# Nine late gathers per two tiles in place of eight, in a top-k memory attention kernel

**Trace summary.** The page is one execution under the profiler, slowest core; times in us unless marked ns, Lnnn a source line. Parts: engine busy times, 40 slices in busy tenths (PEclk is TensorE's granted clock), DMA queues, the critical chain, the costliest instruction groups (busy, mean ns, idle before and its releaser), DMA issues.

```text
span 10140.5 us, 159994 instructions
## 1 busy us (share of the span) xinstructions
PE 5109.8 (50%) x18400; PEld 3823.4 (38%) x18400; DVE 7117.2 (70%) x32144; ACT 1806.0 (18%) x5568; POOL 7516.2 (74%) x7945
## 2 busy tenths in 40 slices
PE   6554454554545445454444445445454454554545
PEld 3333343333333333333333333333333343433333
DVE  5776767767667667677677677676776776767767
ACT  3111111111111111111111111111111111111111
POOL 2777777777777777777777777777777777777776
PEclk8776766767767677676777777677677676767767
DMA  2333333333333333333333333333333333333333
GB/s 59 111 110 110 110 110 110 110 111 110 110 110 110 111 110 110 110 110 110 110 110 110 110 110 110 110 110 110 110 110 110 110 111 110 110 110 110 110 110 102
DMA packets 476317, 1101.30 MB, mean 109 GB/s; under 512 B 162352, under 2 KB 220336, under 8 KB 475056
## 3 DMA queue, kind: packets, MB, share of 16 engines
q0 software_dynamic: 380928, 1040.70, 35.9%
q1 hardware_dynamic: 73616, 38.31, 1.5%
q10 hardware_dynamic: 20640, 11.58, 0.5%
HBM read 1085.74 MB, written 4.19 MB: 107 GB/s over the span
## 4 chain that ended last, share of the span: by engine, by line
POOL 73%; issue 24%; PE 1%; DVE 1%; ACTq 0%; POOLq 0%; ACT 0%; DMA 0%; DVEq 0%
POOL big L338 73%; PE bank L537 0%; ACTq L243 0%; PE bank L564 0%; PE bank L548 0%; POOLq L332 0%; PE bank L607 0%; DMA big<-table,row_index 0%; DMA keys_sb<-keys_t 0%; POOLq L335 0%; POOLq L333 0%; PE bank L511 0%; ACT big L386 0%; PE bank L519 0%; DVE h_stats L726 0%
## 5 line engine op out<-in xcount | busy, mean ns | idle before, releaser
L338 POOL DMA_INDIRECT big<-table,row_index x7936 | 7515.0, 947 | 2604.0 <-issue 2602.1
L607 PE MATMUL bank<-big,diags 128*128 128x256 f32 x8192 | 3123.5, 547 | 3861.0 <-DMA big<-table,row_index 3758.1
L607 PEld LDWEIGHTS bank<-big,diags 128*128 128x128 f32 x8192 | 2227.5, 286 | 4556.3 <-issue 3398.7
L867 DVE SCALAR_TENSOR_TENSOR bank<-big,weight,bank 128x256 f32<-128x256 f32 x3072 | 1504.5, 490 | 107.9
L947 DVE TENSOR_TENSOR bank<-bank,causal 128x128 f32<-128x128 f32 x512 | 152.3, 297 | 1323.7 <-PE bank L617 1323.3
L485 ACT ACTIVATE probs_t<-bank 128x512 f32<-128x512 f32 (+3 forms) x512 | 223.5, 437 | 4207.2 <-PE bank L632 3522.5
L473 ACT ACTIVATE probs<-bank,neg_max 128x512 f32<-128x512 f32 (+3 forms) x512 | 269.7, 527 | 2381.2 <-issue 1987.6
L852 DVE TENSOR_TENSOR diags<-bank,weight 128x1024 f32<-128x1024 f32 x513 | 619.7, 1208 | 53.7 <-issue 53.7
L648 PE MATMUL bank<-probs_t,v_store 128*128 128x128 f32 x2560 | 439.3, 309 | 254.2 <-ACT probs_t L485 254.1
L648 PEld LDWEIGHTS bank<-probs_t,v_store 128*128 128x128 f32 x2560 | 419.6, 221 | 329.2 <-ACT probs_t L485 298.0
L632 PE MATMUL bank<-ident,probs 128*128 128x128 f32 x1280 | 277.2, 322 | 492.8 <-DVE probs L942 492.6
(11 more groups left out here) (125 smaller groups left out, 7763.1 us busy)
## 6 DMA issues: line engine op xcount, KB each, us to landing
big<-table SPq DMA_DIRECT2D x22528, 1.0 KB
big<-table ACTq DMA_DIRECT2D x10240, 1.0 KB
big<-table,row_index POOLq DMA_INDIRECT x7936, 2.9
x_in<-x SPq DMA_DIRECT2D x67, 64.0 KB
v_store<-x SPq DMA_DIRECT2D x16, 256.0 KB, 2.7
out<-result SPq DMA_DIRECT2D x64, 64.0 KB
k_store<-adj SPq DMA_DIRECT2D x1, 1024.0 KB, 11.5
diags<-wqpk_t ACTq DMA_DIRECT2D x1, 512.0 KB, 8.1
```

Source lines behind the costliest of these rows:

```text
L338: pool.indirect_dma_start(out=rows[:, h % RING, k, :], out_offset=None, in_=table, in_offset=bass.IndirectOffsetOnAxis(ap=row_index[:, h, ...
L607: mm(ps_kv[:, 0:2 * P], diags[:, c % 2, k, :], rows[:, (c % HEADS) % RING, DVE_ROWS + k, :], start=(k == 0), stop=False)
L867: own.add(v.scalar_tensor_tensor(out=ps_part[:, 0:2 * P], in0=rows[:, r, k, :], scalar=weight[:, h, k:k + 1], in1=ps_part[:, 0:2 * P], op0 ...
```

**Old kernel.**

| what | value |
|---|---|
| median of 3 runs | 10143.44 us (10140.73 to 10144.58) |
| profiled execution, own time | 10142.58 us |
| its span | 10140.5 us |
| POOL busy | 7516.2 us (74%) |
| DVE busy | 7117.2 us (70%) |
| PE busy | 5109.8 us (50%) |
| ACT busy | 1806.0 us (18%) |
| chain that ended last | POOL 73%, issue 24% |
| DMA engines, mean rate | 109 GB/s |

**Reference program.**

```python
q = (x @ Wq).reshape(b, n, HEADS, DIM) * DIM ** (-0.5)
kv_scores, indices = _pk(x, Wq_pk, pk_keys)     # product keys: softmax of 16 scores and 16 row numbers
ind = indices + offsets[None, None, :, None]    # offsets = head * NUM_KV
k = jnp.einsum('bnhk,bnhkd->bnhd', kv_scores, keys_table[ind])
v = jnp.einsum('bnhk,bnhkd->bnhd', kv_scores, values_table[ind])
sim = jnp.einsum('bihd,bjhd->bhij', q, k)
...
attn = jax.nn.softmax(sim, axis=-1)             # causal
out = jnp.einsum('bhij,bjhd->bhid', attn, v)
out = out.transpose(0, 2, 1, 3).reshape(b, n, HEADS * DIM)
return out @ Wo
```

**Modification.** Late gathers go by units of two tiles (16 units, `PERIOD`) in place of heads: units 1, 3, 5, 7, 8, 10, 12, 14 and 15 of each 16 leave out the sixteenth gather. SP copies 80 rows of each in place of 88, ACT 48 in two pieces of 24 in place of 40. ACT's pieces all stand at one place of its loop, after the exponential, by a table (`ACT_PLAN`: for each unit of the loop, how far ahead, first row, rows); the pieces of the next batch's unit 1 are issued in the batch before, and those of the first unit 1 ahead of the loop. Three buffers hold the lines of row numbers in place of four. SP's loop runs over pairs of tiles.

```diff
-LATE_HEADS = (1, 3, 5, 7)
-SP_ROWS = 88
-ACT_ROWS = ((88, 20), (108, 20))
+PERIOD = 16
+LATE_UNITS = (1, 3, 5, 7, 8, 10, 12, 14, 15)
+LATE_BUFFERS = 3
+SP_ROWS = 80
+ACT_PLAN = {0: [(3, 80, 24)], 1: [(3, 104, 24)], 2: [(5, 80, 24)], 3: [(5, 104, 24)], 4: [(7, 80, 24)],
+            5: [(7, 104, 24), (8, 80, 24)], 6: [(8, 104, 24)], 7: [(10, 80, 24)], 8: [(10, 104, 24)],
+            9: [(12, 80, 24)], 10: [(12, 104, 24)], 11: [(14, 80, 24)], 12: [(14, 104, 24)], 13: [(15, 80, 24)],
+            14: [(15, 104, 24), (17, 80, 24)], 15: [(17, 104, 24)]}
...
+def is_late(u):
+
+    return u % PERIOD in LATE_UNITS
...
+def late_buffer(u):
+
+    return LATE_UNITS.index(u % PERIOD) % LATE_BUFFERS
...
-            with pool.Fori(0, BATCH * TILES) as t:
-                for h in range(HEADS):
-                    s = t * HEADS + h
+            with pool.Fori(0, BATCH * UNITS // PERIOD) as period:
+                for u in range(PERIOD):
+                    h, s = u % HEADS, period * PERIOD + u
...
-                        for k in range(first, last - (last == TOPK and h in LATE_HEADS)):
+                        for k in range(first, last - (last == TOPK and is_late(u))):
...
-            def fetch_late_rows(b, c, part):
-
-                first, count = ACT_ROWS[part]
-                for u in range(UNITS):
-                    if u % HEADS in LATE_HEADS and c == max(u - (PREP_AHEAD - 1), 0) + part:
-                        act.wait_ge(late_index_ready, late_count(b * TILES + u // HEADS, u % HEADS))
-                        act.sem_inc(act_gate, 1)
-                        fetch_rows(act, u % HEADS, first, count)
+            def fetch_late_rows(b, c):
+
+                for ahead, first, count in ACT_PLAN[c % PERIOD]:
+                    u = c // PERIOD * PERIOD + ahead
+                    act.wait_ge(late_index_ready, late_count(b, u))
+                    act.sem_inc(act_gate, 1)
+                    fetch_rows(act, u, first, count)
...
+            act.wait_ge(late_index_ready, 1)
+            for c in range(PERIOD):
+                for ahead, first, count in ACT_PLAN[c]:
+                    if ahead == PERIOD + 1:
+                        fetch_rows(act, 1, first, count)
...
-                        fetch_late_rows(b, c, 1)
...
-                        fetch_late_rows(b, c, 0)
+                        fetch_late_rows(b, c)
...
+            act.wait_ge(late_rows_in[1], 16 * (P - SP_ROWS))
```

More of the change, by code:

```diff
@@ L62, with late_count @@
 LOW_BITS = 15
-def late_count(t, h):
-    return t * len(LATE_HEADS) + LATE_HEADS.index(h) + 1
+def is_late(u):
+    return u % PERIOD in LATE_UNITS
+def late_count(b, u):
+    periods, first = b * (UNITS // PERIOD) + u // PERIOD, u % PERIOD
+    return periods * len(LATE_UNITS) + LATE_UNITS.index(first) + 1
+def late_buffer(u):
+    return LATE_UNITS.index(u % PERIOD) % LATE_BUFFERS
 class Chain:
@@ L171, in build @@
         late_column = sb("late_column", [P, 1])
-        late_index = sb("late_index", [1, len(LATE_HEADS), P], i32)
+        late_index = sb("late_index", [1, LATE_BUFFERS, P], i32)
         weight = sb("weight", [P, HEADS, TOPK])
@@ L220, in build @@
             sem(n) for n in ("late_column_made", "late_turned", "late_index_ready"))
-        late_rows_in = {h: sem(f"late_rows_in{h}") for h in LATE_HEADS}
+        late_rows_in = {h: sem(f"late_rows_in{h}") for h in sorted({u % HEADS for u in LATE_UNITS})}
         combined, kv_ready, kq_mm, kq_ready = sem("combined"), sem("kv_ready"), sem("kq_mm"), sem("kq_ready")
@@ L233, in build, with fetch_rows @@
         ps_late = bank[0][0:1, 2 * NUM_KEYS:2 * NUM_KEYS + P]
-        def fetch_rows(eng, h, first, count):
+        def fetch_rows(eng, u, first, count):
             _, at = nc.values_load_multi_w_load_instructions(
-                late_index[:, LATE_HEADS.index(h), first:first + count], engines=[eng.engine],
+                late_index[:, late_buffer(u), first:first + count], engines=[eng.engine],
                 min_val=0, max_val=(HEADS * NUM_KV - 1) * ROW_BYTES,
@@ L242, in fetch_rows @@
                 p = first + i
-                eng.dma_start(rows[p:p + 1, h % RING, LATE, :].bitcast(mybir.dt.uint8),
-                              table_bytes[bass.ds(at[i], ROW_BYTES)].unsqueeze(0)).then_inc(late_rows_in[h], 16)
+                eng.dma_start(rows[p:p + 1, u % RING, LATE, :].bitcast(mybir.dt.uint8),
+                              table_bytes[bass.ds(at[i], ROW_BYTES)].unsqueeze(0)).then_inc(late_rows_in[u % HEADS], 16)
         block = ctx.enter_context(nc.Block())
@@ L268, in _, with fetch_late_rows @@
             sp.dma_start(x_in[:, 0, :], x_tiles[2]).then_inc(x_in_ready[0], 16)
-            def fetch_late_rows(t, h):
-                if h not in LATE_HEADS:
+            def fetch_late_rows(t, late, u):
+                if not is_late(u):
                     return
-                sp.wait_ge(late_index_ready, late_count(t, h))
+                sp.wait_ge(late_index_ready, late)
                 sp.sem_inc(sp_gate, 1)
-                sp.wait_ge(combined, t * HEADS + h + 1)
+                sp.wait_ge(combined, t * HEADS + u % HEADS + 1)
                 sp.sem_inc(sp_gate, 1)
                 for first in range(0, SP_ROWS, SP_LOAD):
-                    fetch_rows(sp, h, first, min(SP_LOAD, SP_ROWS - first))
+                    fetch_rows(sp, u, first, min(SP_LOAD, SP_ROWS - first))
             def store_result(t, half):
@@ L291, in load_x_in, with one_tile @@
                              ).then_inc(x_in_ready[j], 16)
-            def one_tile(t, i):
+            def one_tile(t, late, i, first=False):
                 for h in range(HEADS):
-                    fetch_late_rows(t, h)
-                    if h == 1:
-                        store_result(t - 1, i)
+                    u = i * HEADS + h
+                    fetch_late_rows(t, late + late_count(0, u) if is_late(u) else 0, u)
+                    if h == 1 and not first:
+                        store_result(t - 1, 1 - i)
                     if h == 4:
-                        result_landed(t - 1)
-                        load_x_in(t, i)
-            for h in range(HEADS):
[L303 to L306, removed]
-                for i in range(2):
[L308 to L312, removed]
+                        if not first:
+                            result_landed(t - 1)
+                        load_x_in(t, 1 - i)
+            per_pair = late_count(0, 2 * HEADS + LATE_UNITS[0]) - 1
+            one_tile(0, 0, 0, first=True)
+            one_tile(1, 0, 1)
+            with sp.Fori(0, BATCH * TILES // 2 - 1) as t2:
+                for i in range(2):
+                    one_tile(t2 * 2 + 2 + i, (t2 + 1) * per_pair, i)
+            store_result(BATCH * TILES - 1, 1)
+            result_landed(BATCH * TILES - 1)
             for j in range(2):
@@ L578, in score, with turn_late_index @@
                    fold[:, h, :, :].rearrange("p s k -> p (s k)"), start=True, stop=True).then_inc(scores_mm, 1)
-            def turn_late_index(t, h):
-                if h in LATE_HEADS:
-                    pe.wait_ge(late_column_made, late_count(t, h))
+            def turn_late_index(b, u):
+                if is_late(u):
+                    pe.wait_ge(late_column_made, late_count(b, u))
                     nc.tensor.transpose(ps_late, late_column[:, :], ident[:, :]).then_inc(late_turned, 1)
@@ L600, in _ @@
                     turn_late_index(0, u - 2)
-                    if u - 2 in LATE_HEADS:
+                    if is_late(u - 2):
                         pe.wait_ge(late_index_ready, late_count(0, u - 2))
@@ L618, in _ @@
                            start=True, stop=True).then_inc(sim_ready, 1)
-                        turn_late_index(b * TILES + (c + PREP_AHEAD - 1) // HEADS, (c + PREP_AHEAD - 1) % HEADS)
+                        turn_late_index(b, c + PREP_AHEAD - 1)
                     if c < UNITS:
@@ L635, in _ @@
                     if c < UNITS:
-                        gathers = GROUPS[2][1] - GROUPS[2][0] - (h in LATE_HEADS)
-                        pe.wait_ge(rows_in[2][h], (b * TILES + ti + 1) * (16 * gathers))
+                        gathers = GROUPS[2][1] - GROUPS[2][0] - is_late(c)
+                        of_head = [GROUPS[2][1] - GROUPS[2][0] - is_late(u) for u in range(h, 2 * HEADS, HEADS)]
+                        pairs, odd = b * (TILES // 2) + ti // 2, ti % 2
+                        pe.wait_ge(rows_in[2][h], pairs * (16 * sum(of_head)) + 16 * sum(of_head[0:odd + 1]))
                         combine(c, PE_ROWS - 2, PE_ROWS - 2 + gathers)
-                        if h in LATE_HEADS:
+                        if is_late(c):
                             pe.wait_ge(late_rows_in[h], 16 * P)
@@ L808, in pick_sums, with pack_and_sort @@
                                                op0=ALU.is_equal, op1=ALU.mult))
-            def pack_and_sort(u, h):
+            def pack_and_sort(u, h, late):
                 own.wait()
@@ L835, in pack_and_sort @@
```

(12 more changed lines are left out.)

**Predicted.** GpSimd's gather issue, one every 1.252 us, was taken to bound the kernel: 10143.4 less 40 for 32 gathers left out, plus 3 at the end, gives 10106 us, range 10099 to 10124.

**After the run.** The edit hardly moved the run time (-0.32%).

| | before | after |
|---|---|---|
| median of six runs each (before: the three above and three more) | 10142.62 us | 10110.11 us |
| lowest to highest | 10140.73 to 10144.58 | 10108.49 to 10111.53 |
| profiled span | 10140.5 us | 10108.5 us |
| last gather of GpSimd starts | 10119.9 us | 10080.7 us |
| from there to the end of the span | 20.6 us | 27.8 us |

The changed kernel takes 0.9968 of the time before (95% interval 0.9958 to 0.9978): 32.5 us less. The last two lines of the table split the 32.0 us between the two spans: GpSimd was done 39.2 us earlier, and 7.2 us of it were lost behind its last gather.

A forecast was written before the change was run, and what follows sets the result against it.

The forecast's parts named there:

- GpSimd sets the pace: Attention stage: GpSimd starts a gather every 1.252 us, so leaving out 32 saves 40 us if nothing else becomes slower.
- SP's loop just fits: SP's row copies, transfers and store over two tiles: about 301 us, a little below the 309.2 of GpSimd's 247 gathers.
- Late rows of units 10 and 15: Rows copied by SP may come some 5 us after the gathers; GpSimd, about two units ahead through four ring slots, shouldn't notice.
- ACT's pieces cost nothing on the path: ACT's issue of 24 rows takes about 7.7 us, inside the 11.43 us that it otherwise waits for PE.
- The end: Kernel's end, behind the last gather: late rows of the last unit should cost about 3 us there.
- The rival: SP's loop costs 313 us a pair and paces the kernel: 122 us more, about 10225 us; chance of slower 0.09.

**Why the prediction was right, and which term was off.**

The changed kernel is 32.5 us faster because GpSimd, whose gathers follow one another almost without a wait, issues 32 of them fewer: its last gather started 39.2 us earlier. 7.2 us of that were lost behind it, where the prediction gave 3. (A late unit is one whose sixteenth gather is left out; SP copies 80 of its 128 rows one by one, which is a fetch, and ACT 48 in two pieces.)

**GpSimd sets the pace: right.** The prediction took 1.252 us for each gather left out, 40 us for 32. GpSimd's last gather started 39.2 us earlier (10119.9 to 10080.7 us), with no wait for a slot and 3.7 us for indices. With one late unit per two tiles taken back and all the rest of the change kept, the kernel took 10143.35 us, 1.0002 of the time before. So the cause of the gain is the number of gathers that GpSimd issues; of ACT's new order no gain shows. The Trainium skill, Perfetto Trace Analysis, "What 'DMA-bound' means", names the case in which the issuing engine's track is solid with DMA slices as a bound of its own, apart from busy DMA engines. The trace agrees, but for 0.30 us of the engine's own issue between two slices: gathers of 0.946 us start every 1.252 us, while the DMA engines are busy 39% of the time.

**SP's loop just fits: right, its sum 4 us low.** The prediction put SP's loop over two tiles at about 301 us, below the 309.2 of 247 gathers: 291 of issuing, and 9 from the row that the next result needs to the store of that result. In the trace SP issued for 295.2 us and then waited 11.7 for the result. With 88 rows in place of 80 the loop took 333.0 us and the kernel 10853.96; there the result came 10.2 us behind the last row. (Of the 9 us, 3 were for a row to land; no row that the prediction names shows them. A gather took 2.9 us to land before the change, the last late row 1.94 after it.) With these 10.2 the changed kernel's loop comes to 305.4 us, an estimate, so the margin was real and some 4 us a loop.

**Late rows of units 10 and 15 come some 5 us late and GpSimd does not notice: right.** In one loop of the trace PE waited 2.4 us for the late rows of unit 10 of the 16 (counted from 0) and 5.8 us for those of unit 15; over the whole span it idled 231.8 us for late rows, and GpSimd's pace did not change.

**ACT's pieces cost nothing on the path: right for GpSimd in the loop, but not for the reason given.** A piece of 24 rows took 7.6 to 8.2 us (7.7 forecast). That it fits inside the time that ACT waits for PE was read from one unit. It does not in most: in 318 of 512 units, 87 before, ACT's copy of `probs_t` waited for ACT's own issue, and PE waited 784.4 us for `probs_t`, 254.1 before. PE had time to spare, as it waited 2841.5 us for gathers (3758.1 before), and that hid it. In the last two units of the kernel ACT also issues pieces for a unit behind the end, which nobody reads and which the prediction overlooked. Left out alone they showed no gain (34.0 us less than before, where the change had 32.5).

**The end: the mis-sized term.** The prediction gave the end 3 us and showed no working for it; it cost 7.2 (the span ended 27.8 us behind the start of the last gather, 20.6 before), so the gain was 32.5 us in place of 37. The mechanism was the one named: the last unit's rows are the last of five fetches of SP in the last tile, and they land late. But PE waited 5.00 us for them, and what follows the wait ran at a granted clock of 0.52 instead of 1.00: the twelve matmuls from there to the end of the attention took 3.49 us in place of 1.76, so 1.7 us more. The half microsecond that is left lies ahead of the wait. With the late units of each two tiles turned by eight (0, 2, 4, 6, 7, 9, 11, 13 and 15 of the 16), so that SP has four fetches in the last tile, the kernel took 10104.31 us; with ACT's pieces for units behind the end left out as well 10102.47, 41.1 us below before. Then PE waited for nothing but gathers in its work on the last unit, the granted clock was 1.00 in that stretch, and the end stood 22.3 us behind the last gather. Within the noise that is the whole gain of the 32 gathers.

The rival, SP's loop at 313 us and a kernel of 10225 us, did not come, but it was the right one to fear: eight rows more per fetch made the loop 333.0 us long and the kernel slower than before.

**What to carry to other kernels.**

Where one engine's issue sets the pace and it waits for next to nothing, work taken off it is worth its issue interval (here 39.2 us for 32 gathers), until the engine that takes the work over closes its own loop more slowly; add up that loop with its waits before moving work. Look separately at what stands behind the last item of the pace-setter: lateness that ring slots hide in the loop is paid at the end (here 5.00 us of waiting and 1.7 of slower matmuls), so let the burst of moved work fall into another place than the last tile. The Trainium skill, Perfetto Trace Analysis, "DMA Optimizations", says that balancing across the engines that can issue may help when descriptor generation is the limit; here it did, by 32.5 us, and with eight rows more per fetch on SP the kernel took 712 us longer than before (10853.96 against 10141.67 in the runs taken beside it).

**What the runs showed of the hardware.**

One 1 KB copy of a row costs its issuing engine about 0.4 us in all (9 x 80 rows and four transfers in 295.2 us on SP; 24 rows in 7.6 to 8.2 us on ACT). So, as an estimate, 128 rows by single copies take some 50 us of issuing on SP and ACT to save 1.25 us on GpSimd. Not expected: in the last unit, what follows a wait of PE runs slower too. The unit's eight attention matmuls kept PE busy for 1.78 us behind a wait of 5.00 for late rows, and for 1.73 behind one of 2.48 (without ACT's pieces for units behind the end). They took 1.25 us behind a wait of 2.18 for `probs_t` (with the late units turned by eight), and 1.05 where there was no wait (with both, and in the kernel before). In the changed kernel the granted clock was 1.00 in the idle stretch, 0.52 in the 3.5 us behind it and 0.60 in the 4.2 us; so the wait cost some 1.7 us more than its own length. Why the clock falls there stays open.
